# Group statistics, the first image's norms, the order of the first jobs and 110 unread transpositions in an eight-core two-layer attention kernel

### Which function is being tuned?

```python
def _gn(v, G=32, eps=1e-5):
    B_, C_, H_, W_ = v.shape
    g = v.reshape(B_, G, C_ // G, H_, W_)
    m = jnp.mean(g, axis=(2, 3, 4), keepdims=True)
    s = jnp.var(g, axis=(2, 3, 4), keepdims=True)
    return ((g - m) / jnp.sqrt(s + eps)).reshape(v.shape)

# layer 0, on _gn(x): val and xq are 1x1 convolutions 192 -> 256, cut into 8 heads and 2 x 2 folds;
# each fold is pooled to 2 x 2 centres
cn = centers / jnp.clip(jnp.linalg.norm(centers, axis=-1, keepdims=True), EPS)
xn = xf / jnp.clip(jnp.linalg.norm(xf, axis=-1, keepdims=True), EPS)
sim = jax.nn.sigmoid(beta + alpha * jnp.einsum('bmc,bnc->bmn', cn, xn))
idx = jnp.argmax(sim, axis=1)
mask = jax.nn.one_hot(idx, PH * PW, axis=1, dtype=sim.dtype)
sim = sim * mask
agg = jnp.einsum('bmn,bnc->bmc', sim, vf) + center_values
agg = agg / (mask.sum(axis=-1, keepdims=True) + 1.0)
out = jnp.einsum('bmn,bmc->bnc', sim, agg)
# folds put back together, then the 1x1 convolution W2, b2
...
# layer 1, on _gn(x): q, k, v by a 1x1 convolution 192 -> 576, 6 heads of 32, windows of 7 x 7 around each pixel
attn = jnp.stack([jnp.einsum('bhdyx,bhdyx->bhyx', q, kp[:, :, :, i // win:i // win + H, i % win:i % win + W]) for i in range(win * win)], axis=2)
attn = attn + bias_table.T[None, :, :, None, None]
attn = jax.nn.softmax(attn, axis=2)
for i in range(win * win):
    dy, dx = (i // win, i % win)
    out = out + attn[:, :, i][:, :, None] * vp[:, :, :, dy:dy + H, dx:dx + W]
# then the 1x1 projection 192 -> 192
...
x = x + _L0_conv_ref(_gn(x), ...)
x = x + _L1_conv_ref(_gn(x), ...)
```

### Which lines change?

The 110 transpositions (`WARM`) follow the side jobs of eight supersteps of the first image; they turn the 128 x 128 identity into a bank of scores that is written over before it is read. For the first image alone, ScalarE takes the square root of the squared token norms and VectorE the reciprocal, in two parts, where GpSimd took both as a power. For all images: the stand-in mean is now that of a group's patches (a `shift` job on TensorE), the mean and the second moment are two matmuls into one bank of one job, and the variance is the moment minus the square of the offset, plus epsilon. The bank of `mean` is emptied earlier in VectorE's superstep, and the first band's normalisation follows at once, one superstep earlier. The exponential of the sigmoid stands earlier in ScalarE's superstep, and that of the second part one superstep later. In the first jobs of the attention layer the values of bands 0 and 1 come before the queries and keys, and projections stand last in a superstep. The first three sets of channel squares are taken one superstep later. In the excerpt declarations are left out, and so is most of the context.

```diff
@@ -82,10 +82,15 @@
 MEAN0, CENTRE, CHUNKS, SUMS, OUT, MEAN1, HEAD = 7, 8, 11, 26, 28, 32, 33
-COSINES, SIGMOIDS, MINIMA, FIRSTS_OF, MASKS = (18, 23), (19, 23), (20, 24), (21, 25), (22, 25)
+COSINES, MINIMA, FIRSTS_OF, MASKS = (18, 23), (20, 24), (21, 25), (22, 25)
+ADDED, SQUARED = (1, 2, 3, MEAN0 - 1), (2, 3, 4, MEAN0 - 1)
+WARM = {-SS + CHUNKS - 2: 12, -SS + CHUNKS - 1: 8, -SS + SUMS - 4: 20, -SS + SUMS - 3: 20, -SS + SUMS - 2: 16,
+        -SS + SUMS: 6, -SS + OUT - 1: 12, -SS + MEAN1: 16}
...
@@ -96,8 +101,8 @@
+    put(ADDED[0] + 1, 0, "shift", 0)
     put(MEAN0, 0, "mean", 0)
-    put(MEAN0, 2, "var", 0)
...
@@ -114,8 +119,9 @@
         put(OUT + n // 4, 1, "out0", n)
+        if n % 8 == 1:
+            put(OUT + n // 4, 1, "shift", 1 + n // 8)
     put(MEAN1, 0, "mean", 1)
-    put(MEAN1, 2, "var", 1)
...
@@ -126,10 +132,10 @@
-    for step, job in ((HEAD - SS, ("qk", 0, 0)), (HEAD - SS + 1, ("qk", 0, 1)), (HEAD - SS + 1, ("qk", 1, 1)),
-                      (HEAD - SS + 2, ("qk", 0, 2)), (HEAD - SS + 2, ("v", 0, 0)), (HEAD - SS + 3, ("v", 0, 1)),
-                      (HEAD - SS + 3, ("v", 1, 0)), (0, ("v", 1, 1)), (0, ("qk", 1, 2)), (1, ("qk", 2, 1)),
-                      (1, ("qk", 1, 0)), (2, ("qk", 2, 2)), (4, ("qk", 2, 0)), (4, ("v", 2, 0)), (5, ("v", 2, 1))):
+    for step, job in ((HEAD - SS, ("v", 0, 0)), (HEAD - SS, ("v", 0, 1)), (HEAD - SS + 1, ("v", 1, 0)),
+                      (HEAD - SS + 1, ("v", 1, 1)), (HEAD - SS + 2, ("qk", 0, 1)), (HEAD - SS + 2, ("qk", 0, 0)),
+                      (HEAD - SS + 3, ("qk", 1, 1)), (0, ("qk", 0, 2)), (0, ("qk", 1, 0)), (1, ("qk", 1, 2)),
+                      (1, ("qk", 2, 1)), (2, ("qk", 2, 2)), (4, ("qk", 2, 0)), (4, ("v", 2, 0)), (5, ("v", 2, 1))):
...
@@ -152,6 +158,7 @@
         own = [job for k in range(B) for job in attention[k].get(g - SS * k, [])]
+        own.sort(key=lambda job: job[0] == "proj")
...
@@ -541,9 +550,11 @@
                     chunk(img, c)
-                    inverse_norms(img, c - 2)
-                inverse_norms(img, TT - 2)
-                inverse_norms(img, TT - 1)
+                    if img:
+                        inverse_norms(img, c - 2)
+                if img:
+                    inverse_norms(img, TT - 2)
+                    inverse_norms(img, TT - 1)
...
@@ -646,6 +657,14 @@
                 now, turned = duos(g), duos(g - TURN)
+                lay = cluster(g)
+                if lay:
+                    own, k = lay
+                    for n in range(4):
+                        if k == OUT + 1 + n:
+                            act.wait_ge(s_emp["dve"].sem, EMPTIED["out0", own, 4 * n + 3])
+                            squares(own, 2 * PIECES + 2 * n + 1, [(n // 2, 2 * (n % 2) + 1)])
...
@@ -653,14 +672,14 @@
                         copy_attention(img, d)
-                lay = cluster(g)
                 if lay:
-                    own, k = lay
-                    for n in range(4):
-                        if k == OUT + 1 + n:
-                            act.wait_ge(s_emp["dve"].sem, EMPTIED["out0", own, 4 * n + 3])
-                            squares(own, 2 * PIECES + 2 * n + 1, [(n // 2, 2 * (n % 2) + 1)])
+                    for part, (lo, hi) in enumerate(PARTS):
+                        if k == COSINES[part] + 1:
+                            if own == 0 and part == 0:
+                                act.wait_ge(s_neg.sem, 1)
+                            act.wait_ge(s_z.sem, s_z.at(own, part + 1))
+                            some = cosv[:, lo:hi, :].rearrange("p c n -> p (c n)")
+                            nc.scalar.activation(some, some, ACT.Exp, bias=NBETA, scale=NA).then_inc(s_e.sem, 1)
...
@@ -674,29 +693,25 @@
                 if lay:
-                    for n, at in enumerate((1, 2, 3, MEAN0 - 1)):
+                    for n, at in enumerate(SQUARED):
                         if n == 0:
-                            act.wait_ge(s_shift.sem, s_shift.at(own, 1))
-                            act.wait_ge(s_x[own % 2][0].sem, 16 * (own // 2 + 1))
-                        for group in ((1,), (2,), (3,))[n - 1] if n else ():
-                            act.wait_ge(s_x[own % 2][group].sem, 16 * (own // 2 + 1))
+                            act.wait_ge(s_emp["dve"].sem, EMPTIED["shift", own, 0])
+                        act.wait_ge(s_x[own % 2][n].sem, 16 * (own // 2 + 1))
                             if n % 2 == 0:
-                                act.wait_ge(s_shift.sem, s_shift.at(own, 2 + n // 2))
+                                act.wait_ge(s_emp["dve"].sem, EMPTIED["shift", own, 1 + n // 2])
                     for part, (lo, hi) in enumerate(PARTS):
-                        if k == SIGMOIDS[part]:
-                            if own == 0 and part == 0:
-                                act.wait_ge(s_neg.sem, 1)
-                            act.wait_ge(s_z.sem, s_z.at(own, part + 1))
-                            some = cosv[:, lo:hi, :].rearrange("p c n -> p (c n)")
-                            nc.scalar.activation(some, some, ACT.Exp, bias=NBETA, scale=NA).then_inc(s_e.sem, 1)
+                        if own == 0 and k == COSINES[part] - 1:
+                            act.wait_ge(s_nd.sem, 2 * hi)
+                            nc.scalar.activation(nrm[:, 32 * lo:32 * hi], nrm[:, 32 * lo:32 * hi], ACT.Sqrt).then_inc(s_norms.sem, 1)
...
@@ -736,9 +751,6 @@
                     nc.vector.tensor_reduce(ssum[:, :], osum[:, :, :], AX.X, ALU.add).then_inc(s_sum.sem, 1)
-                dve.wait_ge(s_sum.sem, s_sum.at(img, g + 1))
-                nc.vector.scalar_tensor_tensor(dsum[:, :], nshift[:, :], float(NPIX), ssum[:, :], ALU.mult, ALU.add)\
-                    .then_inc(s_dsum.sem, 1)
...
@@ -752,7 +764,14 @@
                 if stage == "cosines":
-                    dve.wait_ge(s_root.sem, s_root.at(img, 2 * hi))
+                    if img:
+                        dve.wait_ge(s_root.sem, s_root.at(img - 1, 2 * hi))
+                    else:
+                        dve.wait_ge(s_norms.sem, part + 1)
+                        nc.vector.tensor_scalar(norms, norms, 1.0e-12, None, ALU.max).then_inc(s_inverse.sem, 1)
+                        dve.wait_ge(s_inverse.sem, 2 * part + 1)
+                        nc.vector.reciprocal(norms, norms).then_inc(s_inverse.sem, 1)
+                        dve.wait_ge(s_inverse.sem, 2 * part + 2)
...
@@ -799,21 +818,24 @@
-                    nc.vector.tensor_scalar(nmean[:, :], ps[0:HC, 0:2], -1.0, None, ALU.mult).then_inc(s_nmean.sem, 1)
-                    nc.vector.tensor_tensor(off[:, :], ps[0:HC, 0:2], nshift[:, :], ALU.add).then_inc(done, 1)
-                    dve.wait_ge(done, EMPTIED[job])
-                    dve.wait_ge(s_dsum.sem, s_dsum.at(img, g + 1))
-                    nc.vector.scalar_tensor_tensor(offh[:, :], off[:, :], NPIX / 2.0, dsum[:, :], ALU.mult, ALU.subtract)\
-                        .then_inc(s_off.sem, 1)
+                    nc.vector.tensor_tensor(off[:, :], ps[0:HC, 0:2], nshift[:, :], ALU.add).then_inc(s_off.sem, 1)
+                    nc.vector.tensor_reduce(veps[:, g, :], ps[0:HC, 2:2 + 2 * PIECES].rearrange("p (t k) -> p t k", t=2),
+                                            AX.X, ALU.add).then_inc(s_moment.sem, 1)
                     dve.wait_ge(s_off.sem, s_off.at(img, g + 1))
-                    nc.vector.scalar_tensor_tensor(ssq[:, :, PIECES], offh[:, :], 2.0, off[:, :], ALU.mult, ALU.mult)\
-                        .then_inc(s_dev.sem, 1)
-                elif kind == "var":
-                    g = job[2]
-                    nc.vector.tensor_reduce(veps[:, g, :], ps[0:HC, 0:2 * (PIECES + 1)].rearrange("p (t k) -> p t k", t=2),
-                                            AX.X, ALU.add).then_inc(done, 1)
-                    dve.wait_ge(done, EMPTIED[job])
-                    nc.vector.tensor_scalar(veps[:, g, :], veps[:, g, :], EPS, None, ALU.add).then_inc(s_veps.sem, 1)
+                    nc.vector.scalar_tensor_tensor(off2[:, :], off[:, :], -1.0, off[:, :], ALU.mult, ALU.mult).then_inc(s_off2.sem, 1)
+                    nc.vector.tensor_scalar(nmean[:, :], ps[0:HC, 0:2], -1.0, None, ALU.mult).then_inc(done, 1)
+                    dve.wait_ge(s_moment.sem, s_moment.at(img, g + 1))
+                    dve.wait_ge(s_off2.sem, s_off2.at(img, g + 1))
+                    nc.vector.scalar_tensor_tensor(veps[:, g, :], veps[:, g, :], EPS, off2[:, :], ALU.add, ALU.add)\
+                        .then_inc(s_veps.sem, 1)
+                elif kind == "shift":
+                    n = job[2]
+                    if n == 0:
+                        nc.vector.tensor_scalar(nshift[:, :], ps[0:HC, 0:2], -NPIX / (POOL * POOL), None, ALU.mult)\
+                            .then_inc(done, 1)
+                    else:
+                        nc.vector.tensor_scalar(nshift[:, n - 1:n], ps[0:HC, 0:1], -NPIX / (16.0 * FOLD), None, ALU.mult)\
+                            .then_inc(done, 1)
...
@@ -864,25 +886,18 @@
```

(61 more changed lines are left out.)

### What does the profiler show before the change?

The page is one execution under the profiler, slowest core; times in us unless marked ns, Lnnn a source line. Parts: engine busy times, 40 slices in busy tenths (PEclk is TensorE's granted clock), DMA queues, the critical chain, the costliest instruction groups (busy, mean ns, idle before and its releaser), DMA issues.

```text
span 1055.9 us, 27879 instructions; the slowest of 8 cores (1042.7 to 1055.9 us)
## 1 busy us (share of the span) xinstructions
PE 926.2 (88%) x10676; PEld 609.4 (58%) x10676; DVE 676.8 (64%) x2221; ACT 633.6 (60%) x2059; POOL 245.3 (23%) x197
## 2 busy tenths in 40 slices
PE   1774888999989898999989998999999989999987
PEld 0542356665666565666656565656666556666654
DVE  7334547745578757755587758755577856566674
ACT  3220338665556667755655758755655756777785
POOL 4595000254720000226540000116650000000000
PEclk9985788999999899999999999999999989999999
DMA  7040022303114014213023104222012103222230
GB/s 184 15 104 1 1 50 49 62 3 75 33 26 93 15 37 104 50 37 76 8 44 78 37 15 113 51 51 51 1 51 61 27 9 80 51 51 54 55 81 28
DMA packets 58860, 53.13 MB, mean 50 GB/s; under 512 B 10196, under 2 KB 55960, under 8 KB 58728
## 3 DMA queue, kind: packets, MB, share of 16 engines
q1 hardware_dynamic: 57380, 50.64, 20.8%
q10 hardware_dynamic: 1348, 0.71, 0.3%
HBM read 31.11 MB, written 20.28 MB: 49 GB/s over the span
## 4 chain that ended last, share of the span: by engine, by line
PE 60%; DVE 14%; ACT 8%; issue 5%; POOL 5%; DMA 4%; SPq 3%; ACTq 0%; DVEq 0%; POOLq 0%
PE bank L1142 9%; PE bank L1003 8%; PE bank L1131 8%; PE bank L1035 7%; PE bank L989 6%; PE bank L1108 6%; PE bank L1084 5%; PE bank L997 4%; POOL nrm L534 3%; DVE msc L723 3%; ACT prob L572 3%; DMA value_map<-vst 3%; ACT probT L580 2%; SPq L460 2%; DVE prob L953 2%
## 5 line engine op out<-in xcount | busy, mean ns | idle before, releaser
L572 ACT ACTIVATE prob<-msc,nmx 128x196 f32<-128x196 f32 x588 | 263.5, 452 | 218.6 <-PE bank L1142 142.2
L723 DVE CUSTOM_DVE_ANT_0 msc<-bank,bmask 128x196 f32<-128x196 f32 x588 | 177.0, 356 | 107.7 <-PE bank L1131 106.8
L534 POOL TENSOR_TENSOR nrm<-nrm,nhalf 112x16 f32<-112x16 f32 x56 | 161.6, 2901 | 34.4 <-DVE nrm L901 34.4
L580 ACT ACTIVATE probT<-bank 112x512 f32<-112x512 f32 (+1 forms) x296 | 167.0, 579 | 2.3 <-PE bank L1142 1.8
L1142 PE MATMUL bank<-id_s,prob 128*112 128x128 f32 x1176 | 166.4, 286 | 0.0
L989 PE MATMUL bank<-xband,qk_s 96*128 96x448 f32 x336 | 145.9, 563 | 7.1 <-DVE xband L712 7.1
L953 DVE TENSOR_TENSOR prob<-prob,rden 128x784 f32<-128x784 f32 x148 | 144.4, 976 | 5.1
L1035 PE MATMUL bank<-wq,xtok 97*112 97x288 f32 x448 | 130.3, 430 | 11.6 <-POOL xtok L525 4.6
L1142 PEld LDWEIGHTS bank<-id_s,prob 128*112 128x112 f32 x1176 | 129.0, 137 | 14.4 <-issue 1.7
L1131 PE MATMUL bank<-kpad,qwin 32*64 32x196 f32 x2352 | 136.5, 344 | 0.5 <-DVE nmx L723 0.5
L1108 PE MATMUL bank<-probT,vring 112*32 112x64 f32 (+1 forms) x4704 | 106.6, 227 | 27.1 <-ACT probT L580 16.6
(11 more groups left out here) (125 smaller groups left out, 975.1 us busy)
## 6 DMA issues: line engine op xcount, KB each, us to landing
vring<-value_map SPq DMA_DIRECT2D x256, 73.5 KB
value_map<-vst SPq DMA_DIRECT2D x56, 168.0 KB
out<-xbuf SPq DMA_DIRECT2D x56, 168.0 KB, 2.0
xbuf<-in_x SPq DMA_DIRECT2D x12, 672.0 KB, 5.8
xbuf<-in_x SPq DMA_DIRECT2D x4, 336.0 KB, 7.0
mask_scratch<-in_table SPq DMA_DIRECT2D x48, 1.5 KB
wq<-in_w1t ACTq DMA_DIRECT2D x2, 192.0 KB
mask_scratch<-bmask SPq DMA_DIRECT2D x1, 294.0 KB
```

The lines of the kernel that those rows point to most:

```text
L534: nc.gpsimd.tensor_tensor(q, q, nhalf[0:TOK, 0:1].broadcast_to([TOK, 16]), ALU.pow).then_inc(s_root.sem, 1)
L572: last = nc.scalar.activation(prob[:, n % PROBS, j, 0:NK], msc[:, n % SCORED, j, :], ACT.Exp, bias=nmx[:, n % SCORED, j:j + 1], scale=-1.0 ...
L580: nc.scalar.activation(probT[:, d % 2, 0:m], psT[d % 2][0:KA, 0:m], ACT.Copy).then_inc(s_trs.sem, 1)
L723: last = nc.vector.tensor_tensor_reduce(out=msc[:, n % SCORED, j, :], in0=psS[j][:, NK * (n % 2):NK * (n % 2) + NK], in1=bmask[:, pair, :] ...
```

### What were the times without the change?

| what | value |
|---|---|
| time, median of 3 | 1059.86 us (1057.67 to 1122.64) |
| profiled execution, its own time | 1057.72 us |
| its span, slowest core | 1055.9 us |
| spans of the 8 cores | 1042.7 to 1055.9 us |
| TensorE busy | 926.2 us (88%) |
| VectorE, ScalarE, GpSimd busy | 676.8, 633.6, 245.3 us |
| TensorE busy in 200 to 1000 us | 745.82 us of 800 |
| last output job of image 0's first layer ends | about 130 us |

### What was predicted before the run?

Bound: a chain across engines (GpSimd, later TensorE at half clock) in the first image's lone supersteps, TensorE itself after about 160 us. Four terms sum to 27 us, from 1058 to 1031, stated as 1032; range 1018 to 1046 us.

### Did it help?

The kernel now needs 2.4% less time.

The changed kernel takes 1034.54 us (median of 4, lowest 1032.77) against 1059.68 us in the same measurement: a ratio of 0.9763, 95% interval 0.9738 to 0.9789, which is faster by 2.4%. The profiled execution took 1035.17 us, its slowest core 1033.4 us.

The account below looks back on a forecast made before the run.

Parts of the forecast that it names:

- the fourth: Second statistics: no more waiting for a chain of small operations; 3 us saved from squares' waits (7.5 us) and steps behind.
- The first step: First image's norms: without GpSimd's powers, which end near 93 us, the features too end sooner; 10 us saved.
- The second step: First image, 100 to 120 and 130 to 140 us: unread transpositions raise TensorE's low clock; 8 us net saved.
- The third step: Four image starts: values first cuts TensorE's waits for value strips, 10.2 us in all; 6 us saved.
- The rival: First image: features bound by TensorE at 0.67 clock, transpositions don't raise it; about 1047 us, within 2% (chance 0.26).

### Why was the prediction right in its time and wrong in one term?

The prediction was 1032 us, with a range of 1018 to 1046, from four gains of 10, 8, 6 and 3 us; the time is 1034.54 us, 2.4% faster. The sum held, the shares did not.

**The main cause of the measured gain, the largest single part of it, is the earlier end of the second statistics at each image's turn (where one image's attention gives way to the next one's), and the larger part of its worth is TensorE's clock.** With that end alone put back (the bank of means emptied late, the first band normalised one superstep later), the kernel took 1046.38 us: 1.5 of the 2.4% gone (ratio 0.9913 against 0.9763). Its wait was only 1.8 us per image, but behind it TensorE ran at a granted clock of 0.58 (360 to 365 us), where the changed kernel shows 1.00, and sixteen value matmuls took 5.43 us instead of 2.78. With fourteen unread transpositions put into that wait, and the band just as late, it took 1036.29 us, and the clock was 1.00 at all three turns on all eight cores. The two levels are 1.2 and 2.4 GHz; TensorE had been idle for most of the 1.8 us before the fall.

The step that failed is the fourth: "the second statistics no longer wait for a chain of small operations ... I count 3 us". It was mis-sized by four times or more: putting the end back costs 12.4 us in the three stretches of the traces, some 16 us by the ratios. It priced a wait by its length. Of the 12.4 us, 5.5 were more idle time and the rest slower work. Filling the wait without shortening it took the time at half clock in these stretches from 39.3 to 20.5 us and won back 9.8 us. The trace of before held the sign of more: behind the 2.5 us wait for the squares at the turn, eight turns of probabilities took 1.96 us instead of 1.08, and the clock of 365 to 370 us was 0.50.

The first step, GpSimd's powers replaced, 10 us: right at its place. From the first features to the sums it was 66.1 us before and 54.7 after (medians of each core's own stretch). With the powers put back on GpSimd in the changed kernel the sums came 8.7 us later, and the end 5.3 us. The Trainium skill, "ScalarE: Activation LUTs", section "What ACT_TABLE_LOAD costs", gives 1283 ns for a table load; the trace agrees, with four loads of 1.28 us on the square roots' and exponentials' lines.

The second step, the clock of the first image, 8 us net: right in direction, with the gain in part elsewhere than forecast. Without the transpositions the kernel took 1038.57 us, 4 to 7 us more by the times, the traces and the ratios. The 56 ahead of the sums didn't save them: they ended 4.75 us too soon, the clock fell to 0.5 at 94.5 us, and the sums took 4.64 us, as before the change. The forecast named the stretches of 100 to 120 and of 130 to 140 us. The 20 ahead of the features, which it didn't price, start them 1.8 us later, but the first sixteen feature matmuls then take 3.9 instead of 7.1 us. With what follows from that the sums come 1.4 us sooner, and the first maxima 3.9 us sooner. The Trainium skill, "TensorE: Matmul & The Clock Gate", section "What's actually happening", says that "the default state is throttled, and activity releases the throttle". The traces agree, with 0.50 behind idle time and 1.00 behind work.

The third step, values first, 6 us: the waits of 10.2 us for value strips fell to 0.3 as said. On the kernel before, the order alone brought the time to 1049.16 us, a gain of 0.9%. With the old order put back in the changed kernel it cost 6.6 us by the ratios but 2.1 us in the traces, and nothing in the three stretches between images. Order and statistics shorten the same turn of the image, so their gains don't add up. How they share it stays open: with the new order and a late end, the three stretches sum to 719.2 us on the kernel before and to 726.5 us on the changed kernel.

One step was missing: the start got slower. The first features begin at 39.1 instead of 32.7 us. The stand-in mean now needs a matmul, and TensorE's first one waits for a 2.67 us fill of a row of ones, which ends at 13.2 us, and VectorE takes the next sums (1.84 us) before it reads the result; so the squares start at 16.5 instead of 11.0 us and all eight, 1.05 us each, follow from there. Of these 5.5 us, 1.1 stand ahead of it all: the first sums start at 8.0 instead of 6.9 us, when their pixels have landed. 1.8 us more are the 20 early transpositions. The first part is read from the two traces and was not tried in a run. It happens to cancel much of what the prediction left out at the image turns; that the time fits so well is luck in this part.

The rival, that the features were bound by TensorE and the transpositions would not raise the clock (1047 us), was wrong in both halves: the powers were worth 8.7 us at the sums, and the transpositions 4 to 7 us in all.

### What carries over to other kernels?

Price a short wait of TensorE by what the clock does behind it, not by its length: look in the windows for a granted clock under 1.00 and compare the same matmuls on either side. Where the wait can't be taken out, unread transpositions in a bank that TensorE already owns, up to the moment the data comes, buy back most of it (1046.38 to 1036.29 us here). Placed so that 4.75 us without work follow, they left the work behind them as slow as it was.

Don't trust a clock of 1.00 in a window near a kernel's start without looking at the matmuls: sixteen of them took 7.06 us there, and 4.16 us a little later.

Undo parts one at a time, and compare in more than one measure: here four single undoings (the end of the statistics, the transpositions, the order, the powers) cost some 16, 7, 7 and 6 us by the ratios, more than the 25 us of the whole, but 12.4, 5.7, 2.1 and 5.3 us by the traces' spans, together 25.5 of 26.1 us. That they nearly add up there doesn't show that they are independent, as the order and the statistics act on the same turn and a slower start is hidden among them.

### What did the runs show of the hardware?

Behind an idle time of 1.8 us at an image's turn the granted clock was down to 0.58 (360 to 365 us), and sixteen matmuls there took 5.43 instead of 2.78 us, 2.65 us more. Fourteen transpositions of 128 x 128 in that wait, 1.69 us in all, went with a clock of 1.00. In contrast 56 of them in 6.1 us did not carry the clock over the following 4.75 us.

At the kernel's start, where TensorE had done little, the first sixteen feature matmuls took 7.06 us. Behind 20 transpositions they took 3.91 us.

A power on GpSimd of 112 x 16 elements takes 2.9 us. A square root on ScalarE of 112 x 128 elements takes 0.3 us and the reciprocal on VectorE 0.95 us, eight times the elements in less than half the time; the table loads, 1.28 us each, come on top.
